# Ternary FFN inside a two-layer transformer kernel: down product from unsplit fp32 activations

**Trace summary.** The page is one execution under the profiler, slowest core; times in us unless marked ns, Lnnn a source line. Parts: engine busy times, 40 slices in busy tenths (PEclk is TensorE's granted clock), DMA queues, the critical chain, the costliest instruction groups (busy, mean ns, idle before and its releaser), DMA issues. The chain is left out here.

```text
span 446.2 us, 6417 instructions; the slowest of 8 cores (440.5 to 446.2 us)
## 1 busy us (share of the span) xinstructions
PE 396.0 (89%) x2338; PEld 259.6 (58%) x2338; DVE 326.1 (73%) x584; ACT 223.0 (50%) x355; POOL 115.5 (26%) x147
## 2 busy tenths in 40 slices
PE   4398786999999999999988899949999999999987
PEld 3277544555555555544766678735555665564576
DVE  4845593774687487564579999844999999998663
ACT  4135102555655555687442444628645654667512
POOL 5900020000100100000007620304745645667300
PEclk8589895899999999999999999979999999999999
DMA  7027982005604600010029104660536366343010
GB/s 194 11 96 201 259 112 73 0 2 76 144 1 58 91 1 0 4 66 6 1 64 358 53 0 97 151 164 15 132 72 167 90 182 160 93 97 74 25 48 24
DMA packets 23195, 38.67 MB, mean 87 GB/s; under 512 B 3992, under 2 KB 10904, under 8 KB 23036
## 3 DMA queue, kind: packets, MB, share of 16 engines
q1 hardware_dynamic: 23164, 38.27, 35.0%
HBM read 21.08 MB, written 4.92 MB: 58 GB/s over the span
## 5 line engine op out<-in xcount | busy, mean ns | idle before, releaser
L510 DVE TENSOR_REDUCE a_part_max<-psum 128x1 f32<-128x512 f32 (+3 forms) x152 | 92.3, 659 | 45.4 <-PE psum L678 31.9
L633 ACT ACTIVATE a_probs<-psum 128x512 f32<-128x512 f32 (+1 forms) x152 | 82.8, 577 | 55.1 <-PE psum L706 22.9
L674 PE MATMUL psum<-a_k,a_q 128*128 128x512 f32 (+3 forms) x192 | 71.3, 421 | 5.7 <-DMA a_k<-key_scratch 4.7
L706 PE MATMUL psum<-a_q,a_k 128*128 128x512 f32 (+3 forms) x192 | 70.0, 411 | 4.0 <-DMA a_q<-a_max_low 4.0
L1279 ACT ACTIVATE arena<-psum 128x896 f32<-128x896 f32 (+4 forms) x48 | 38.8, 809 | 48.7 <-PE psum L1548 48.1
L1245 POOL TENSOR_TENSOR arena<-arena,keep_sb 128x128 f32<-128x128 f32 x64 | 50.5, 807 | 32.3 <-ACT arena L1301 32.3
L674 PEld LDWEIGHTS psum<-a_k,a_q 128*128 128x128 f32 x192 | 38.9, 208 | 28.5 <-DVE a_part_max L510 19.9
L1369 DVE TENSOR_TENSOR arena<-arena 128x896 f32<-128x896 f32 (+6 forms) x52 | 48.4, 932 | 3.5 <-PE psum L1569 1.2
L706 PEld LDWEIGHTS psum<-a_q,a_k 128*128 128x128 f32 x192 | 37.7, 200 | 16.4 <-ACT a_probs L633 8.9
L1547 PE MATMUL psum<-queries,keys_hh 128*128 128x512 f32 (+4 forms) x96 | 36.9, 390 | 7.8 <-DMA queries<-a_q_low 7.0
L1569 PE MATMUL psum<-arena,a_values 128*64 128x512 f32 (+7 forms) x256 | 41.1, 424 | 1.1 <-POOL arena L1245 1.0
(11 more groups left out here) (197 smaller groups left out, 711.5 us busy)
## 6 DMA issues: line engine op xcount, KB each, us to landing
keys_hh<-a_k_high SPq DMA_DIRECT2D x26, 128.0 KB, 2.4
queries<-a_q_high SPq DMA_DIRECT2D x26, 128.0 KB, 2.4
a_q<-query_scratch SPq DMA_DIRECT2D x24, 128.0 KB
a_k<-key_scratch SPq DMA_DIRECT2D x24, 128.0 KB
a_raw<-w SPq DMA_DIRECT2D x3, 768.0 KB, 4.5
key_scratch<-a_probs SPq DMA_DIRECT2D x8, 256.0 KB, 5.2
arena<-wq SPq DMA_DIRECT2D x1, 2048.0 KB, 12.8
a_wo<-wo SPq DMA_DIRECT2D x8, 256.0 KB, 3.4
```

The source lines that it names most:

```text
L510: nc.vector.reduce_max(part_max[:, h:h + many, qb, s], bank[:, 0:many * width].rearrange("p (h n) -> p h n", h=many), AXIS.X).then_inc(sma ...
L633: nc.scalar.activation(probs[:, kb % 2, h:h + many, q0:q1], score_bank(n, many, q1 - q0), ACT.Exp, scale=HD0 ** -0.5).then_inc(exps_done, 1)
L674: last = nc.tensor.matmul(to, q3[quad % 2][:, h, qb * P:qb * P + P], k3[quad % 2][:, h, 512 * s:512 * s + width], start=True, stop=not dia ...
L706: last = nc.tensor.matmul(to, k3[quad % 2][:, h, kb * P:kb * P + P], q3[quad % 2][:, h, q0:q1], start=True, stop=not diagonal)
```

**Old kernel.**

| what | us |
|---|---|
| median of 3 runs | 451.01 (449.56 to 451.31) |
| profiled execution, span of the slowest core | 446.2 |
| spans of the eight cores | 440.5 to 446.2 |
| first up matmul of the FFN stage to last down matmul | 229.1 to 272.4 |

**Reference program.**

```python
x = x + attention0(layernorm(x))
x = x + ffn0(layernorm(x), w1, w3, w2)      # the change acts here
x = x + attention1(layernorm(x))
x = x + expert_ffn1(layernorm(x))

def ffn0(x, w1, w3, w2):                    # x: 2 x 1024 x 256, hidden width 682
    def ternary_quant(w):
        s = mean(abs(w)); q = clip(round(w / s), -1, 1) * s
        return w + stop_gradient(q - w)
    g = silu(x @ ternary_quant(w1).T) * (x @ ternary_quant(w3).T)
    return g @ ternary_quant(w2).T
```

**Patch.** The activations of the chunk are written once, as fp32, by the gate product itself, into one of two buffers (one for each block); rounding and rest are gone, and so are the semaphores on them. The down product is 4 fp32 matmuls per chunk in place of 8 in fp32r, on the same signs read as fp32; the zero matmul is fp32 too.

```diff
-        gate, product = sb("gate", [P, 2, 512]), sb("product", [P, 2, 512])
-        zeros = sb("zeros", [P, P], FP32R)
-        hidden_h, hidden_l = sb("hidden_h", [P, HC, 512], FP32R), sb("hidden_l", [P, HC, 512], FP32R)
+        gate = sb("gate", [P, 2, 512])
+        zeros = sb("zeros", [P, P])
+        hidden = [sb(f"hidden{n}", [P, HC, 512]) for n in range(2)]
+        down_signs = signs[2].bitcast(FP32)
...
                     dve.wait_ge(gates_done, n + 1)
-                    nc.vector.tensor_tensor(product[:, c % 2, :], psum[:, UP[1] + c % 2, :], gate[:, c % 2, :],
-                                            ALU.mult).then_inc(products_done, 1)
-                    dve.wait_ge(products_done, n + 1)
-                    if i > 0:
-
-                        if c + 1 < HC:
-                            dve.wait_ge(downs_done, (HC - 1) * (i - 1) + c + 1)
-                        else:
-                            dve.wait_ge(out_ready, 4 * i)
-                    nc.vector.tensor_copy(hidden_h[:, c, :], product[:, c % 2, :]).then_inc(high_done, 1)
-                    dve.wait_ge(high_done, n + 1)
-                    nc.vector.tensor_tensor(hidden_l[:, c, :], product[:, c % 2, :], hidden_h[:, c, :],
-                                            ALU.subtract).then_inc(hidden_done, 1)
+                    nc.vector.tensor_tensor(hidden[i % 2][:, c, :], psum[:, UP[1] + c % 2, :], gate[:, c % 2, :],
+                                            ALU.mult).then_inc(hidden_done, 1)
...
-                        pe.wait_ge(products_done, n - 1)
+                        pe.wait_ge(hidden_done, n - 1)
...
-                            both = signs[2][:, 0:2, :].rearrange("p c n -> p (c n)")
+                            both = down_signs[:, 0:2, :].rearrange("p c n -> p (c n)")
                             nc.tensor.matmul(out_pair(t), zeros[:, :], both, start=True, stop=False)
                     for t in range(4):
-                        for n, part in enumerate((hidden_h, hidden_l)):
-                            last = nc.tensor.matmul(out_bank(t), part[:, c, t * P:t * P + P], signs[2][:, c, :], start=False,
-                                                    stop=(t % 2 == 1 and c + n == HC))
+                        last = nc.tensor.matmul(out_bank(t), hidden[i % 2][:, c, t * P:t * P + P], down_signs[:, c, :],
+                                                start=False, stop=(t % 2 == 1 and c + 1 == HC))
                         if c == HC - 1:
                             last.then_inc(out_ready, 1)
-                    if c < HC - 1:
-                        last.then_inc(downs_done, 1)
```

More of the change, by code:

```diff
@@ L829, in ternary_ffn @@
         xn = sb("xn", [P, TT // 2, DM])
-        gate, product = sb("gate", [P, 2, 512]), sb("product", [P, 2, 512])
-        zeros = sb("zeros", [P, P], FP32R)
-        hidden_h, hidden_l = sb("hidden_h", [P, HC, 512], FP32R), sb("hidden_l", [P, HC, 512], FP32R)
+        gate = sb("gate", [P, 2, 512])
+        zeros = sb("zeros", [P, P])
+        hidden = [sb(f"hidden{n}", [P, HC, 512]) for n in range(2)]
+        down_signs = signs[2].bitcast(FP32)
         zeros_set = sem("zeros_set")
-        (scale_ready, up_ready, gates_done, products_done, high_done, hidden_done, downs_done, out_ready,
-         added) = map(sem, ("scale_ready", "up_ready", "gates_done", "products_done",
-                            "high_done", "hidden_done", "downs_done", "out_ready", "added"))
+        (scale_ready, up_ready, gates_done, hidden_done, out_ready, added) = map(sem, (
+            "scale_ready", "up_ready", "gates_done", "hidden_done", "out_ready", "added"))
         BLOCKS = SEQ // 512
@@ L859, in _ @@
                     measure_rows(nc, dve, rows, t)
-                nc.vector.memset(zeros[:, :].bitcast(FP32), 0.0).then_inc(zeros_set, 1)
+                nc.vector.memset(zeros[:, :], 0.0).then_inc(zeros_set, 1)
                 nc.vector.tensor_tensor(scale_out, scales[:, 1:2], scales[:, 2:3], ALU.mult).then_inc(scale_ready, 1)
```

**Estimate beforehand.** TensorE was to replace VectorE as the stage's limit: 36.4 us of work (up, down, zeros, turns) plus about 2 of waiting make 38.5 against 43.3. Of the 4.8 us saved, 4.5 was counted: 446.5 us, range 444.0 to 449.0.

**Outcome.** Slower: a run takes 0.97% more time than it did.

The changed kernel takes 455.06 us (median of 6 runs, 453.44 to 457.82) beside 451.34 us (median of 6) for the kernel before, where 446.5 was forecast; the ratio is 1.0097 with a 95% interval of 1.0073 to 1.0120, that is 4.4 us slower (3.3 to 5.4).

A forecast was written before the change was run, and what follows sets the result against it.

The forecast's parts named there:

- VectorE bounds the stage before, and the change takes rounding and rest away from it: FFN stage: VectorE is 5.87 and 5.90 of 6 us busy; rounding (10.1 us) and rest (13.2 us) leave it.
- TensorE becomes the limit: FFN stage: VectorE's remaining work is well under 43.3 us, so TensorE takes over, its own work estimated at 36.4 us.
- Four fp32 matmuls start 0.22 us apart and cost 0.86 us a chunk, 1 us less than before over the stage: Down product in the FFN stage: 0.86 us a chunk against 0.94 in fp32r, saving about 1 us over 12 chunks.
- Zero matmuls, 1.6 us for all four: FFN stage: the four fp32 zero matmuls of 512 columns take 1.6 us, perhaps about 0.8 us of it extra.
- 2 us of waiting that stay: FFN stage: gate and product behind the last up chunk (1.4 us), and ScalarE's wait for the next layer's weights, remain.
- The strongest way to the other side: FFN stage: fp32 matmuls cost 0.43 us each, adding 10 us to TensorE; stage 49 us, kernel 456; any slower result 0.04.

**Why the prediction was wrong.**

The forecast was 446.5 us, 4.5 us faster; the kernel is 4.4 us slower. The main cause: an fp32 matmul of 128 x 128 weights and 256 columns occupies TensorE for 0.43 us, and not 0.22 as the forecast had it, so the 4 of a chunk take 1.72 us where 8 in fp32r took 0.94 to 0.96.

- **VectorE bounds the stage before, and the change takes rounding and rest away from it: right.** With that relief alone, and TensorE's count of fp32r matmuls that of the kernel before (the low part is left out, and each down matmul is issued twice on the high part), the kernel took 443.31 us, ratio 0.9831, and the stage 36.9 us instead of 43.0.
- **TensorE becomes the limit: right.** In the changed kernel it is busy 6.00 of 6 us. With VectorE's rounding and rest put back beside the fp32 matmuls the kernel took 456.21 us, which its interval does not tell from the changed kernel, and the stage stayed within 0.1 us in the median of the cores (48.65 beside 48.6; 0.7 more on the core that was longest).
- **Four fp32 matmuls start 0.22 us apart and cost 0.86 us a chunk, 1 us less than before over the stage: the step that failed.** The price came from a row of the kernel before that reads "x4" and spans 1.03 us, taken for four matmuls of the code. It holds two: in the changed kernel, too, every fp32 matmul leaves two records (96 for 48 down matmuls). That line of code (the output projection of the first attention) issues 8 row tiles x 2 = 16 matmuls, and its source view has 32 records:

```profile
L809 PE MATMUL psum<-own,a_probs x32: 379/379/483, 216.2 to 226.7; 128*128 128x256 f32 x32
```

  The Trainium skill, "FP8 and Floating Point Precision", section TensorE Precision Notes, has true fp32 as 4 passes through the array. The trace comes near it: 0.43 us a call is 3.6 times the 0.12 us from start to start of one fp32r down matmul of the same shape, and it is spread over two records of 0.21.
- **Zero matmuls, 1.6 us for all four: failed for the same reason.** They took 3.4 us (1.71 for a pair). With them alone back in fp32r the stage shrank by 2.6 us, to 46.0, and the kernel to 453.39 us, ratio 1.0045.
- **2 us of waiting that stay: too much.** With VectorE's relief alone and fp32r down matmuls, where TensorE is quickest, nothing but the entry wait (0.9 us) was left. Gate and product of the last chunk hide behind the down products of the two chunks before it, and the wait for weights was 0.4 us on ScalarE and none on TensorE.
- **The strongest way to the other side was this one, with the right price of a matmul:** fp32 matmuls at 0.43 us each, stage 49 us, kernel 456. The stage took 49.0 us to the end of the last matmul and the kernel 455.06. That the stage came out so close is partly luck: the rival's sum kept the 2 us of waiting, which did not come, and priced the zeros 1.8 us short, and the two cancel. What was wrong was its chance, 4% for any slower kernel: counting a line's calls in the code against its count in the trace would have settled it before.

The stage, from the start of its first up matmul to the start of its last down record, goes in three steps, each measured by a run that ends there: 43.0 us, less 6.1 for VectorE's relief, is 36.9; plus 9.1 for the fp32 down matmuls is 46.0 (12 x 0.77 is 9.2); plus 2.6 for the fp32 zeros is 48.6, net 5.6 more. The kernel moves alike, by the ratios: less 7.6 us, plus 9.7, plus 2.3, net 4.4.

What stays open: against the kernel before, the whole kernel gained 1.5 us more (7.6 beside 6.1) and lost 1.2 less (4.4 beside 5.6) than the stage, while the changed kernel and the one with VectorE's relief alone differ by nearly the same in both (12.0 us and 11.7). The intervals are 1 us and more to each side, and the stage of the kernel before was read from one execution, where it differs by 1.8 us from core to core; no experiment started from it. Nor was it tried how much of the 6.1 us comes from fewer passes on VectorE, and how much from the end of its contention with GpSimd (last section).

**What to carry to other kernels.**

Before a duration is taken from a group of rows, divide its count by the number of calls that the code makes: an fp32 matmul stands in these traces as two records of 0.21 us at 256 columns, so one costs 0.43 us, nearly that of four in fp32r. A split of the activations into two fp32r parts needs little more than half of that (8 calls of 0.12 us a chunk against 4 of 0.43), and giving it up pays only where it frees more than TensorE then spends; here VectorE's relief gave the stage 6.1 us, and the fp32 matmuls, zeros included, cost 11.7. A helper matmul, such as one that only opens a bank with zeros, should keep the cheap type.

**What was not expected of the hardware.**

A full engine need not be a limit: with rounding and rest kept beside the fp32 matmuls VectorE was up to 5.93 of 6 us busy and the stage's median moved by less than 0.1 us. Part of its fullness reads as waiting that counts as busy. In the kernel before, the same rounding takes 0.43 us in one place and 2.13 in another, there until GpSimd's subtraction (2.39 us from 246.48) is over:

```profile
245.24 0.43 DVE L878 CAST f_hidden_h<-f_product 128x512 fp32r<-128x512 f32 x1
...
246.48 2.39 POOL L1924 TENSOR_TENSOR wq_l<-arena,wq_h 128x1024 fp32r<-128x1024 f32 x1 [2.89 <-ACT wq_h L1913]
247.03 2.13 DVE L878 CAST f_hidden_h<-f_product 128x512 fp32r<-128x512 f32 x1
```

It ends 0.29 us after GpSimd does, and so do the other two roundings of that core that were stretched beyond 1.8 us, after the subtractions beside them. The Trainium skill, "SBUF — State Buffer", section Who interferes with whom, calls the port pair that VectorE and GpSimd share the only contention there, an exclusive lock; these rows agree. The gate product, which reads PSUM, kept its 0.68 us throughout (0.677 to 0.692 over the 12), and it alone was left in the changed kernel. Undisturbed, rounding and rest would be 12 x (0.43 + 0.69) = 13.4 us by estimate, where the kernel before spent 23.3. GpSimd splits weights only from 234.3 to 259.4 us there, and all three waits of TensorE for the rest (0.70, 0.44 and 1.90 us) end between 240 and 256. Behind 259.4, VectorE is still full (5.76 of 6 us from 259 to 265), but TensorE waits for it only once more in the stage, 0.21 us. So TensorE was held up where GpSimd stretched VectorE's passes, and hardly where VectorE was merely full. Freed of rounding and rest, the stage ran at one length on all eight cores, where it had varied by 1.8 us; that the lock makes that variation is likely but was not tried. (With both passes kept beside the fp32 matmuls it varied by 0.8 us.)
